# Projecting q as first and second halves of all heads, without rotated copies

## The edit

The weights of q are loaded so that one tile holds the first 32 features of all four heads (`a`) and another the last 32 (`b`). Four tiles of 512 columns replace eight. VectorE multiplies each with the cosines and the sines and joins the pair: first half = a cos - b sin, second half = b cos + a sin, the sign being in the sine table. The rotated weight columns are gone, the steps at which tiles are projected and split move, and the spreading transfers move 32 partitions instead of 64, twice as many of them.

```diff
-PROJ = {0: ("k", 0), 2: ("k", 1), 4: ("q", 0, 0), 6: ("r", 0, 0), 8: ("q", 0, 1), 9: ("r", 0, 1), 11: ("v",),
-        13: ("q", 1, 0), 15: ("r", 1, 0), 17: ("q", 1, 1), 19: ("r", 1, 1)}
+PROJ = {0: [("k", 0)], 2: [("k", 1)], 6: [("a", 0)], 9: [("a", 1)], 13: [("v",)]}
+SECOND = {7: [("b", 0)], 10: [("b", 1)]}
...
-HIGH_AT = {5: 0, 12: 1, 22: 2}
-LOW_AT = {6: 0, 15: 1, 25: 2}
+HIGH_AT = {4: 0, 12: 1, 13: 2}
+LOW_AT = {4: 0, 13: 1, 15: 2}
...
-        now = []
+        now = [] if last else list(SECOND.get(s, []))
...
-ROTATED = [("k", 1), ("r", 0, 1), ("r", 1, 1)]
+ROTATED = [("k", 1), ("b", 1), ("b", 1)]
...
-            sp.dma_start(wraw, w_kv.rearrange("h p n -> p h n")).then_inc(wraw_in, 16)
+            for pair in range(2):
+                for half in range(2):
+                    src = w_kv[:, :, 2 * P * pair:2 * P * pair + P].rearrange("h p (g a f) -> p h g a f", g=2, a=2)
+                    dst = wraw[:, :, half * P + HD * pair:half * P + HD * pair + HD].rearrange("p h (g f) -> p h g f", g=2)
+                    for g in range(2):
+                        sp.dma_start(dst[:, :, g, :], src[:, :, g, half, :]).then_inc(wraw_in, 16)
+            sp.dma_start(wraw[:, :, W_K:], w_kv[:, :, 4 * P:WIN].rearrange("h p n -> p h n")).then_inc(wraw_in, 16)
...
-            def spread_q(n, p, c):
-
-                landed = (qk_in, q1_in)[c]
+            def spread_q_high(n, p, pair, c):
+
+                landed = (qk_in, q1_in)[pair]
                 sp.wait_ge(r_hi, 3 * n + 2 + c)
-                for h in range(2):
-                    src = qhi[HD * h:HD * h + HD, c, :]
-                    sp.dma_start(qB[0:HD, p, 2 * c + h, :], src).then_inc(landed, 16)
-                    sp.dma_start(qA[HD:P, p, 2 * c + h, :], src).then_inc(landed, 16)
+                for g in (2 * pair, 2 * pair + 1):
+                    src = qhi[HH * g:HH * g + HH, c, :]
+                    sp.dma_start(qA[HD + HH * c:HD + HH * c + HH, p, g, :], src).then_inc(landed, 16)
+                    sp.dma_start(qB[HH * c:HH * c + HH, p, g, :], src).then_inc(landed, 16)
+
+            def spread_q_low(n, p, pair, c):
+
+                landed = (qk_in, q1_in)[pair]
                 sp.wait_ge(r_lo, 3 * n + 2 + c)
-                for h in range(2):
-                    sp.dma_start(qA[0:HD, p, 2 * c + h, :], qlo[HD * h:HD * h + HD, c, :]).then_inc(landed, 16)
+                for g in (2 * pair, 2 * pair + 1):
+                    sp.dma_start(qA[HH * c:HH * c + HH, p, g, :], qlo[HH * g:HH * g + HH, c, :]).then_inc(landed, 16)
...
-                    w0 = W_K if kind == "k" else (2 * e[1] + (kind == "r")) * P
+                    w0 = {"a": 0, "b": P, "k": W_K}[kind]
...
-                elif kind == "q":
-                    h = slice(e[2] * 512, (e[2] + 1) * 512)
-                    if e == ("q", 1, 0):
+                elif kind == "a":
+                    h = slice(e[1] * 512, (e[1] + 1) * 512)
+                    v.tensor_tensor(rp1[:, 1, h], src, cosb[:, 0, h], ALU.mult)
+                    v.tensor_tensor(src, src, sinb[:, 0, h], ALU.mult).then_inc(r_mul, 1)
+                    return
+                elif kind == "b":
+                    h = slice(e[1] * 512, (e[1] + 1) * 512)
+                    firsts = side_banks[(bank - 1) % SB]
+                    if e[1] == 0:
                         v.wait_ge(r_lo, 3 * it + 1)
-                    ins = v.tensor_tensor(rp1[:, 1 - e[1], h], src, cosb[:, 0, h], ALU.mult)
-                elif kind == "r":
-                    h = slice(e[2] * 512, (e[2] + 1) * 512)
+                    v.tensor_tensor(rp1[:, 0, h], src, cosb[:, 0, h], ALU.mult).then_inc(r_mul, 1)
                     v.tensor_tensor(src, src, sinb[:, 0, h], ALU.mult).then_inc(r_mul, 1)
-                    v.wait_ge(r_mul, 8 * it + 5 + 2 * e[1] + e[2])
-                    ins = v.tensor_tensor(rp1[:, 1 - e[1], h], src, rp1[:, 1 - e[1], h], ALU.add)
+                    v.wait_ge(r_mul, 10 * it + 6 + 3 * e[1])
+                    v.tensor_tensor(rp1[:, 0, h], firsts, rp1[:, 0, h], ALU.add).then_inc(side_V, 1)
+                    v.wait_ge(r_mul, 10 * it + 7 + 3 * e[1])
+                    ins = v.tensor_tensor(rp1[:, 1, h], rp1[:, 1, h], src, ALU.subtract)
```

More of the change, by code:

```diff
@@ L20 @@
 HKV, G, HD = 4, 4, 64
+HH = HD // 2
 E, HID = 8, 256
@@ L25 @@
 NTT = NTOK // P
-WQK = 2 * 2 * P + 2 * HD + HD
-W_K = 4 * P
+WQK = 2 * P + 2 * HD + HD
+W_K = 2 * P
+WIN = 2 * 2 * P + 2 * HD + HD
 W_V = W_K + 2 * HD
@@ L72 @@
 ROW_AT = 5
-READER = {"max": "V", "row": "A", "k": "V", "v": "V", "q": "V", "r": "V", "turn": "V", "out": "V", "in2": "V", "gap": "-"}
+READER = {"max": "V", "row": "A", "k": "V", "v": "V", "a": "V", "b": "V", "turn": "V", "out": "V", "in2": "V", "gap": "-"}
 def reader(entry):
     return READER[entry[0]]
-PROJ = {0: ("k", 0), 2: ("k", 1), 4: ("q", 0, 0), 6: ("r", 0, 0), 8: ("q", 0, 1), 9: ("r", 0, 1), 11: ("v",),
-        13: ("q", 1, 0), 15: ("r", 1, 0), 17: ("q", 1, 1), 19: ("r", 1, 1)}
+PROJ = {0: [("k", 0)], 2: [("k", 1)], 6: [("a", 0)], 9: [("a", 1)], 13: [("v",)]}
+SECOND = {7: [("b", 0)], 10: [("b", 1)]}
 OUTP = {21: ("turn", 0), 23: ("turn", 1), 25: ("turn", 2), 27: ("turn", 3), 30: ("out", 0), 33: ("out", 1)}
-HIGH_AT = {5: 0, 12: 1, 22: 2}
-LOW_AT = {6: 0, 15: 1, 25: 2}
+HIGH_AT = {4: 0, 12: 1, 13: 2}
+LOW_AT = {4: 0, 13: 1, 15: 2}
 INPUT_AT = {0: {29: (1, 0)}, 1: {31: (1, 1)}, 4: {29: (2, 0)}, 5: {31: (2, 1)}, 8: {33: (3, 0)}, 9: {29: (3, 1)}}
@@ L117, in side_work @@
         if not last and s in PROJ:
-            now.append(PROJ[s])
+            now += PROJ[s]
         if not first and s in OUTP:
@@ L127, in side_work @@
     return steps
-PROLOGUE = ([PROJ[s] for s in sorted(PROJ)] + [("max", G, n) for n in range(len(PIECES))] + [("row", G)]
+PROLOGUE = ([e for s in range(SPR) for e in SECOND.get(s, []) + PROJ.get(s, [])] + [("max", G, n) for n in range(len(PIECES))] + [("row", G)]
             + [("max", G + 1, n) for c in sorted(EARLY) for n in EARLY[c]])
@@ L418, in build @@
         NZERO = -(-(PLACES + BLANKS) // ETILES)
-        NCONST, NLATE = 2, 7
+        NCONST, NLATE, NWRAW = 2, 11, 9
         block = ctx.enter_context(nc.Block())
@@ L459, in _ @@
                              (rbb[:, :], router_b.partition_broadcast(P)), (rw[:, :], router_w),
-                             (cosb[:, :, :], cos_t), (sinb[:, :, :], sin_t)):
+                             (cosb[:, :, :], cos_t), (sinb[:, 1, :], sin_t[:, 1, :]),
+                             *[(sinb[HH * g:HH * g + HH, 0, :], sin_t[HH:HD, 0, :]) for g in range(G)]):
                 sp.dma_start(dst, src).then_inc(late_in, 16)
@@ L477, in spread_k, with spread_q @@
                     sp.dma_start(dst, src).then_inc(qk_in, 16)
-            def spread_q(n, p, c):
-                landed = (qk_in, q1_in)[c]
+            def spread_q_high(n, p, pair, c):
+                landed = (qk_in, q1_in)[pair]
                 sp.wait_ge(r_hi, 3 * n + 2 + c)
-                for h in range(2):
-                    src = qhi[HD * h:HD * h + HD, c, :]
-                    sp.dma_start(qB[0:HD, p, 2 * c + h, :], src).then_inc(landed, 16)
-                    sp.dma_start(qA[HD:P, p, 2 * c + h, :], src).then_inc(landed, 16)
-                sp.wait_ge(r_lo, 3 * n + 2 + c)
-                for h in range(2):
-                    sp.dma_start(qA[0:HD, p, 2 * c + h, :], qlo[HD * h:HD * h + HD, c, :]).then_inc(landed, 16)
+                for g in (2 * pair, 2 * pair + 1):
[4 more added lines that the diff above has]
+                landed = (qk_in, q1_in)[pair]
+                sp.wait_ge(r_lo, 3 * n + 2 + c)
+                for g in (2 * pair, 2 * pair + 1):
+                    sp.dma_start(qA[HH * c:HH * c + HH, p, g, :], qlo[HH * g:HH * g + HH, c, :]).then_inc(landed, 16)
+            def spread_q(n, p, pair):
+                spread_q_high(n, p, pair, 0)
+                spread_q_high(n, p, pair, 1)
+                spread_q_low(n, p, pair, 0)
+                spread_q_low(n, p, pair, 1)
             def spread_row(read, p, g):
@@ L895, in _ @@
                 if t == 2:
-                    act.wait_ge(wraw_in, 16)
+                    act.wait_ge(wraw_in, 16 * NWRAW)
                     act.activation(wsplit[:, :, 0, :], wraw, ACT.Copy).then_inc(w_hi, 1)
@@ L1178, in fill @@
                 kind = e[0]
-                if kind in "kqrv":
+                if kind in "kabv":
                     if e == ("k", 0):
@@ L1198, in fill @@
                     if g == 0 and e[2] == 0:
-                        pe.wait_ge(qk_in, 144 * n + 144)
+                        pe.wait_ge(qk_in, 240 * n + 240)
                     if g == 2 and e[2] == 0:
-                        pe.wait_ge(q1_in, 96 * n + 96)
+                        pe.wait_ge(q1_in, 192 * n + 192)
                     w = min(4, PIECES[e[2]][0][0] + 1 - 4 * PIECES[e[2]][0][1]) * P
@@ L1255, in side @@
                 bank = i % SB
-                nxt = e[0] in ("k", "q", "r", "v") or (e[0] in ("max", "row") and e[1] >= G)
```

(7 more changed lines are left out.)

## The computation

```python
# x: (4, 1024, 128); block 1: x += gate * attention with one head of 128 over a layernorm of x
# block 2: x += gate * (h + moe(h)), with h = x2 + _attention(rmsnorm(x2)); 16 q heads, 4 kv heads, K = 64
def _neg_half(x):
    x1, x2 = jnp.split(x, 2, axis=-1)
    return jnp.concatenate([-x2, x1], axis=-1)

def _attention(x, wq, wk, wv, wo):
    b, t, _ = x.shape
    q = (x @ wq).reshape(b, t, HQ, K)
    k = (x @ wk).reshape(b, t, HKV, K)
    v = (x @ wv).reshape(b, t, HKV, V)
    cos, sin = _rotary_tables(t, K)
    q = q * cos + _neg_half(q) * sin
    k = k * cos + _neg_half(k) * sin
    qg = q.reshape(b, t, G, HKV, K)
    scores = jnp.einsum('btghk,bThk->bghtT', qg, k)
    mask = jnp.tril(jnp.ones((t, t), bool))
    scores = jnp.where(mask, scores, -jnp.inf) / np.float32(np.sqrt(K))
    p = jax.nn.softmax(scores, axis=-1)
    out = jnp.einsum('bghtT,bThv->btghv', p, v).reshape(b, t, HQ * V)
    return out @ wo
# then rmsnorm, a router that picks 2 of 8 experts, and the experts' feed-forward
```

## The kernel as it stood

| what | value |
|---|---|
| median of 3 runs | 1272.46 us (1271.86 to 1273.56) |
| profiled execution, its own time | 1270.77 us |
| its span | 1269.0 us |
| TensorE matmul busy | 1107.8 us (87%) |
| VectorE busy | 1038.3 us (82%) |
| GpSimd busy | 1003.2 us (79%) |
| ScalarE busy | 884.6 us (70%) |
| chain that ended last | PE 56%, DVE 21%, POOL 8%, ACT 7% |

### One profiled run, no edit

The page is one execution under the profiler, slowest core; times in us unless marked ns, Lnnn a source line. Parts: engine busy times, 40 slices in busy tenths (PEclk is TensorE's granted clock), DMA queues, the critical chain, the costliest instruction groups (busy, mean ns, idle before and its releaser), DMA issues.

```text
span 1269.0 us, 35971 instructions
## 1 busy us (share of the span) xinstructions
PE 1107.8 (87%) x14740; PEld 829.9 (65%) x14740; DVE 1038.3 (82%) x2437; ACT 884.6 (70%) x1584; POOL 1003.2 (79%) x799
## 2 busy tenths in 40 slices
PE   4878987699999999999999999999999999623781
PEld 2767876266767667676676777767777677623780
DVE  5587764889898988989989898898989986763875
ACT  3645663398888888888888888888888899211320
POOL 3665776399989989999999998988989899263655
PEclk9889997899999999999999999999999999755985
DMA  6193002321221213122121122222212110014773
GB/s 228 35 195 87 2 2 74 90 56 51 78 58 55 57 49 80 40 71 54 53 76 43 55 56 67 67 52 55 57 51 52 39 29 2 10 36 148 261 262 149
DMA packets 50177, 94.55 MB, mean 75 GB/s; under 512 B 8928, under 2 KB 19168, under 8 KB 49760
## 3 DMA queue, kind: packets, MB, share of 16 engines
q1 hardware_dynamic: 46128, 81.21, 22.6%
q0 software_dynamic: 3888, 11.08, 3.8%
HBM read 43.96 MB, written 16.71 MB: 48 GB/s over the span
## 4 chain that ended last, share of the span: by engine, by line
PE 56%; DVE 21%; POOL 8%; ACT 7%; issue 4%; DMA 2%; SPq 2%; POOLq 0%; DVEq 0%; ACTq 0%
PE psS L1280 7%; PE psS L1279 7%; PE psS L1301 4%; PE psO L1193 4%; PE psS L1302 4%; PE psS L1303 4%; PE psO L1205 4%; PE psT L1205 4%; PE psT L1228 3%; POOL probs L743 2%; POOL rows_in L762 2%; PE psT L1222 2%; ACT probs L952 2%; DVE psT L1688 2%; PE psS L1283 2%
## 5 line engine op out<-in xcount | busy, mean ns | idle before, releaser
L743 POOL TENSOR_TENSOR probs<-arena,probs 128x512 f16<-128x512 f32 x576 | 654.2, 1160 | 72.5 <-ACT probs L952 70.3
L964 ACT ACTIVATE arena<-psS 128x512 f32<-128x512 f32 x576 | 337.8, 586 | 94.4 <-PE psS L1280 56.0
L952 ACT ACTIVATE probs<-arena 128x512 f16<-128x512 f32 x576 | 361.1, 627 | 13.7
L1301 PE MATMUL psS<-vb,probs 128*128 128x65 f16 x2304 | 302.3, 192 | 8.1 <-DVE arena L1754 3.7
L1302 PE MATMUL psS<-vb,probs 128*128 128x64 f16 x2304 | 303.6, 194 | 0.0
L1303 PE MATMUL psS<-vb,probs 128*128 128x65 f16 x2304 | 301.7, 192 | 0.0
L1301 PEld LDWEIGHTS psS<-vb,probs 128*128 128x128 f16 x2304 | 220.2, 97 | 72.3 <-issue 19.7
L1302 PEld LDWEIGHTS psS<-vb,probs 128*128 128x128 f16 x2304 | 215.4, 97 | 59.3
L1279 PE MATMUL psS<-arena 128*128 128x512 f16 (+3 forms) x768 | 250.1, 326 | 0.6 <-ACT arena L964 0.3
L1280 PE MATMUL psS<-arena 65*128 65x512 f16 (+3 forms) x768 | 245.7, 328 | 0.0
L1303 PEld LDWEIGHTS psS<-vb,probs 128*128 128x128 f16 x2304 | 216.7, 98 | 0.0
(11 more groups left out here) (286 smaller groups left out, 2744.1 us busy)
## 6 DMA issues: line engine op xcount, KB each, us to landing
arena<-arena SPq DMA_DIRECT2D x240, 128.0 KB, 2.4
arena<-w_exp_dram SPq DMA_DIRECT2D x40, 384.0 KB, 4.7
arena<-xnT_d SPq DMA_DIRECT2D x16, 512.0 KB, 3.7
wkv<-w_d SPq DMA_DIRECT2D x16, 352.0 KB, 4.3
rows_in<-arena POOLq DMA_DIRECT2D x2, 2580.0 KB, 30.1
arena<-rows_in SPq DMA_DIRECT2D x40, 64.5 KB, 2.1
arena<-x_dram SPq DMA_DIRECT2D x4, 512.0 KB, 5.3
hres<-x_dram SPq DMA_DIRECT2D x4, 512.0 KB, 6.4
```

Source lines behind the costliest of these rows:

```text
L743: pool.tensor_tensor(pl[:, r, :], pf[:, r, :], ph[:, r, :], ALU.subtract).then_inc(lo_P, 1)
L952: act.activation(ph[:, s % RING, :], pf[:, s % RING, :], ACT.Copy).then_inc(b_hi, 1)
L964: act.activation(pf[:, s % RING, :], score_banks[s % SCORES], ACT.Exp).then_inc(b_exp, 1)
L1301: pe.matmul(dst, high, vb[:, p, j, 0:OW], start=first, stop=False, skip_group_check=True)
```

## A guess before measuring

TensorE, busy 98.7%, was taken to set the pace. Per round, 3.2 us saved on matmuls less 2 us given back to waits left 1.2 us, 18 us in all, so 1254 us, range 1237 to 1272 us.

## Timing with the edit

The kernel now needs 2.9% more time.

The changed kernel takes 1308.05 us (median of 4 runs, 1304.07 to 1311.54) against 1272.16 us for the kernel before. The ratio is 1.0289, with a 95% interval of 1.027 to 1.0308: 36 us slower, outside the predicted range and on the other side.

The account below looks back on a forecast made before the run.

Parts of the forecast that it names:

- the predicted range: For the whole changed kernel: 1237 to 1272 us, around a predicted 1254 us.
- TensorE sets the pace, and twelve matmuls less are worth something: In sixteen rounds of 36 steps: TensorE, busy 98.7%, sets the pace; twelve fewer 128x512 matmuls per round shorten it.
- the forecast of 1254 us: For the whole changed kernel: 1254 us, with 1.2 us gained per round, 18 us in all.
- the two stretches that were named: Two profiled stretches of the rounds: TensorE claimed busy 98.7% of both, against 92% for VectorE and 93% for GpSimd.
- 3.2 us saved per round: On TensorE in the rounds: twelve fewer matmuls at 0.27 us each save 3.2 us per round, 49 us over fifteen.
- VectorE's burst and the held banks take back 2 us of the 3.2: Steps 6 to 12: grouped VectorE passes delay ScalarE's copy, TensorE finds side banks taken; 2 us per round given back.
- TensorE is two steps ahead and hides some of it: At the wait around step 12: TensorE runs up to two steps ahead and hides some of it; no size given.
- The doubled transfers cost nothing: In q's spreading: the doubled number of transfers lies beside other work and costs about nothing.
- The start costs nothing: At the kernel's start: the short weight loads lie beside other work and cost about nothing.
- The strongest way to the other side: In fifteen rounds: VectorE's burst stops TensorE 4 us each, above the 3.2 us saved; 1284 us, no own chance given.
- The chance of 0.15 for slower: For the whole kernel: slower by over 0.2% was given 0.15, within 0.2% 0.09, faster by over 0.2% 0.76.

## Looking back

### Why the prediction was wrong

The kernel became slower because the new order of the work makes TensorE wait longer than the saved matmuls are worth. In the fifteen rounds (each of 36 steps) that prepare a next one, TensorE's busy time fell by 1.5 us per round (781.95 to 759.06 us in all), its idle time rose by 3.6 us per round (11.6 to 65.6 us in all), and a round took 55.0 instead of 52.9 us. Another 5.4 us were lost before the first round.

The largest wait is around step 22, where the max tiles of the next round begin. The first two heads now need all four q tiles instead of half of them: twelve passes of VectorE instead of six ahead of ScalarE's first copy, then two copies, two low halves of 2.1 us on GpSimd at steps 13 and 15, where there had been one at 15 and one at 25, and four last transfers instead of two. While GpSimd makes these, its low halves of the exp values come late: TensorE waited for them 27.6 us in fifteen rounds, before the change 0.6 us. Behind them come the transfers: 4.6 us of waits, none before. Further waits are 12.4 us (before 0.8 us) for the first bank of a pair of tiles, held through VectorE's burst in steps 6 to 10, and 11.8 us (before 3.7 us) for an output bank in steps 3 to 6.

Three edits to the changed kernel show that it is this order, and not the amount of work. Work of full size that stands in at a later step runs on spare data in them, and no other work reads its result. With GpSimd's second low half and ScalarE's second copy moved to steps 25 and 22, the 27.6 us became 0.9 us, but the waits for transfers rose from 4.6 to 24.6 us, and the ratio to the kernel before was 1.0233. With six of VectorE's passes moved behind step 13, the 12.4 us became 0.7 us, and the ratio was 1.02. With both, and half as many transfers at the same bytes, all three kinds of wait were gone and the kernel took 1266.93 us, a ratio of 0.9991 instead of 1.0289. The wait for an output bank in steps 3 to 6 stayed in each of them, and its cause stays open.

Point by point:

- *TensorE sets the pace, and twelve matmuls less are worth something.* Right. With the old order of the steps and twelve matmuls of a round cut to 8 columns the kernel took 1250.38 us, 0.9852 of before. This was the sound part of the forecast of 1254 us, and it holds only while the order stays. The shares of VectorE and GpSimd set beside it, 92% and 93%, hold for the first of the two stretches that were named; in the second they are 89 and 91%.
- *3.2 us saved per round.* Too large. I divided the busy time of the 512-column matmuls by their number, 0.27 us, which counts each group's tail. With twelve of a round cut to 8 columns, TensorE's busy time in the fifteen rounds fell by 32.0 us, 2.1 us per round; in the kernel with all three edits, which has twelve fewer, it was 35.9 us less than before the change, 2.4 us per round. Back to back, three of them take 0.65 us in the kernel before, 0.22 us each:

```profile
730.14 0.65 PE psO L1193 x3
```

  The Trainium skill, "TensorE: Matmul & The Clock Gate", section "Wait — 56ns, not 53.3ns?", has 215.7 ns from start to start at 512 columns and the full clock, and this row agrees. In the changed kernel itself only 1.5 us per round went from the busy time.
- *VectorE's burst and the held banks take back 2 us of the 3.2.* This is the step that failed: what the grouping takes back was followed too short a way, and it was 3.6 us of idle time per round. The held banks are real, but they cost 0.8 us: TensorE's idle time in steps 6 to 9 rose from 0.06 to 0.82 us per round, and with six passes moved it went to 0.04 us while the kernel gained only 0.9%. I followed the burst to ScalarE's copy at step 12 and stopped. Behind the copy stood two low halves on GpSimd two steps apart, and I had not asked which work they held up, nor when the first max tile needs them. TensorE's idle time in steps 18 to 24 rose from 0.2 to 2.0 us per round, the largest part, and in steps 3 to 6 from 0.3 to 1.0 us.
- *TensorE is two steps ahead and hides some of it.* Not enough. Its waits for ScalarE stayed small (1.2 us in fifteen rounds), but it waited 27.6 us for the low halves of the exp values of five steps back and 4.6 us for transfers.
- *The doubled transfers cost nothing.* Wrong by a little. With twelve transfers of 64 partitions for 24 of 32, at the same bytes, the ratio was 1.0254 instead of 1.0289. Each issue takes about 0.6 us of the queue (four in 2.49 us). Most of that gain, 3.4 us of 4.8 us between the profiled executions, lies ahead of the rounds.
- *The start costs nothing.* Wrong by 5.4 us. The first exp of the rounds comes at 250.4 instead of 245.0 us, since TensorE waits 13.0 us instead of 5.0 us for the first transfers of q (the changed kernel, then the kernel before); with half as many transfers it comes at 247.0 us:

```profile
PE psO L1225 <- DMA arena<-arena: 13.0, 1, 13.0
```

```profile
PE psO L1205 <- DMA arena<-arena: 5.0, 1, 5.0
```

- *The strongest way to the other side: the burst stops TensorE for 4 us per round, 1284 us.* The side was right, and the extra idle time was near it, 3.6 us per round in the mean of fifteen. That is in part luck: the burst's own share was 0.8 us, and the rest came from waits that this rival didn't name. I also subtracted 3.2 us for the saving instead of the 1.5 us seen in the busy time, and left out the start. The chance of 0.15 for slower was too small: the end of VectorE's pass and the start of ScalarE's copy stood some 2 us apart, against 4.1 us of passes added, which already said that the slack was gone.

The granted clock adds a little: 0.98 from 540 to 800 us instead of 1.00. By the trace's clock records it stood at the lower of its two levels (1.2 instead of 2.4 GHz) for three short stretches there, 10 us in all. Each began just after TensorE had idled for 1.75 to 1.92 us near step 22; not every such idle stretch was followed by one (one of 1.84 us that ended at 390.6 us was not). In the rounds of the kernel before no idle stretch was longer than 0.7 us, and none of the kernel with all three edits was longer than 1.4 us; in both the higher level was granted throughout, but for the first 2 us of these rounds. Of what these edits give together beyond their sum (3.0% against 1.8%) nearly all lies in TensorE's busy time, at the same matmuls. How much of it is the clock was not tried.

### What to carry to other kernels

Fewer operations on the fullest engine help only if what hangs on their result does not come later: before a regrouping, follow each consumer to its deadline, engine by engine and transfer by transfer, and compare the added row of work with the slack that the rows show. Where a result is needed in two parts, look at what the first part needs; here it went from half of the projection to all of it. And when several moved pieces stand in one chain, taking away one lets the next one hold the same place: here the waits for GpSimd went from 27.6 to 0.9 us, and those for transfers from 4.6 to 24.6 us. So test them together as well as singly, and look at idle time, busy time and granted clock apart before the surplus is put down to the chain.

### What the runs showed of the hardware

VectorE's `tensor_tensor` on 128x512 float32 took 0.67 to 0.68 us in all of 90 cases with one operand in PSUM, beside a GpSimd that was busy 90% of these rounds. With both operands in SBUF it took between 0.68 us and 10.9 us, with a median of 1.31 us in 90 cases, beside a GpSimd that was busy 86% (222.77 of 260 us) with two-operand work of its own; six of them per round in place of PSUM readers made the kernel 1379.76 us instead of 1292.45 us. One pair of lines from VectorE's timeline of that kernel (start us, length us):

```profile
872.44 0.68 DVE L1846 TENSOR_TENSOR spare<-trig 128x512 f32<-128x512 f32 x1
...
874.80 1.98 DVE L1846 TENSOR_TENSOR spare<-trig 128x512 f32<-128x512 f32 x1
```

and GpSimd's at the same time, where a low half runs from 874.11 to 876.24 us, beside the second of them:

```profile
870.95 1.16 POOL L767 TENSOR_TENSOR probs<-arena,probs 128x512 f16<-128x512 f32 x1 [0.79 <-ACT probs L976]
872.91 1.24 POOL L767 TENSOR_TENSOR probs<-arena,probs 128x512 f16<-128x512 f32 x1 [0.79 <-ACT probs L976]
874.11 2.13 POOL L733 TENSOR_TENSOR arena<-arena 128x1024 f16<-128x1024 f32 x1
```

GpSimd was idle from 872.11 to 872.91 us, so the first of the two had most of its time to itself. The Trainium skill, "SBUF — State Buffer", section "Who interferes with whom", says that a VectorE instruction with two SBUF inputs contends with a GpSimd instruction that reads SBUF, and one with at most one such input, outside the 2-port perf modes, does not; the first half agrees with these rows, and the second with the 0.67 to 0.68 us of the PSUM readers. Such a pass can be held up by more than one GpSimd instruction. The longest of them:

```profile
443.60 10.90 DVE L1846 TENSOR_TENSOR spare<-trig 128x512 f32<-128x512 f32 x1
```

GpSimd ran nine instructions without a gap meanwhile, from 441.96 to 453.95 us, and the pass ended at 454.50 us, 0.55 us after the last of them. The granted clock of TensorE was 0.93 from 540 to 800 us in that kernel, in which it idled up to 9 us at a time.
